# Fifteen of the thirty-one masks of a quantization piece move from VectorE to GpSimd

### Which function is being tuned?

```python
lora_delta = lora_B @ lora_A * (LORA_ALPHA / LORA_RANK)
cb = codebook / jnp.clip(jnp.max(jnp.abs(codebook)), 1e-08)
scale = jnp.exp(scale_log)
wg = (weight + lora_delta).reshape(O, I // GROUP, GROUP)
normalized = wg / scale
thresholds = (cb[:-1] + cb[1:]) * 0.5
idx = jnp.searchsorted(thresholds, normalized, side='left')
quantized = cb[idx]
w = jax.lax.stop_gradient(quantized - normalized) + normalized
w_q = (w * scale).reshape(O, I)
w_eff = w_q + lora_delta
return x @ w_eff.T
```

### Which lines change?

In the five pieces of 256 columns GpSimd makes the 15 masks of the lower chain (`masks`, between its loads for the next piece and the store of this one). Each may be written once the value is ready and the lower copy three places earlier is done. VectorE makes the 15 upper masks, the joining mask and all copies; each lower copy waits for GpSimd's counter `pool_mask`, behind a no-op, and counts two steps, so that the step counter keeps its total. A piece of VectorE then has 56 instructions in place of 71, cut into eight (in the last pass six) equal shares. The two pieces of 384 columns stay as they were.

```diff
+            def masks(g, i):
+
+                n, width = g * NPIECE + i, PIECES[i][1]
+                for j in range(MID - 1):
+                    done = 4 * (j - 3) + 9 if j >= 3 else 3
+                    wait(q_step, n * QSTEPS + (QSTEPS + done))
+                    nc.gpsimd.tensor_scalar(q_mask[:, 2 * (j % 3), 0:width], q_value[:, 0:width], thr[:, j + 1:j + 2],
+                                            None, ALU.is_gt).then_inc(pool_mask, 1)
+
...
                 for i in range(5):
                     fetch_after(g, last, i)
+                    masks(g, i)
                     finish(g, last, i)
...
-            def piece_steps(n, width):
+            def piece_steps(n, width, by_pool=None):
...
+                def mask_made(i, done):
+                    def run():
+                        dve.wait_ge(q_step, n * QSTEPS + (done + QSTEPS))
+                        dve.wait_ge(pool_mask, by_pool * (MID - 1) + (i + 1))
+                        dve.nop(nofuse=True)
+                    return run
+
-                def take(chain, i, before=None):
+                def take(chain, i, before=None, counts=1):
...
+                if by_pool is not None:
+                    above(1, 0, counted[0])
+                    for i in range(MID - 1):
+                        before = counted[0]
+                        if i + 1 < MID - 1:
+                            above(1, i + 1, before - (i > 0))
+                        take(0, i, mask_made(i, before), counts=2)
+                        take(1, i)
+                else:
+                    above(0, 0, counted[0])
+                    above(1, 0, 0)
+                    for i in range(MID - 1):
+                        if i + 1 < MID - 1:
+                            above(0, i + 1, 0)
+
+                            above(1, i + 1, counted[0] - 1)
+                            take(0, i)
+                        else:
+                            take(0, i, settle())
+                        take(1, i)
...
-                for run in steps[QSTEPS * k // of:QSTEPS * (k + 1) // of]:
+                for run in steps[len(steps) * k // of:len(steps) * (k + 1) // of]:
                     run()
...
-                    steps = piece_steps(g * NPIECE + i, 256)
+                    steps = piece_steps(g * NPIECE + i, 256, g * 5 + i)
```

More of the change, by code:

```diff
@@ L163, in build @@
         q_scale_loaded = sem("q_scale_loaded")
+        pool_mask = sem("pool_mask")
         q_ab_rounded, q_ab_split = sem("q_ab_rounded"), sem("q_ab_split")
@@ L834, in _, with add @@
             nc.vector.reciprocal(e_recip, e_scale).then_inc(scale_ready, 1)
-            def piece_steps(n, width):
+            def piece_steps(n, width, by_pool=None):
                 delta, w, acc = q_delta[:, 0:width], q_value[:, 0:width], q_acc[:, 0:width]
-                steps = []
-                def add(make, after=None, before=None):
-                    at = len(steps)
+                steps, counted = [], [0]
+                def add(make, after=None, before=None, counts=1):
+                    at = counted[0]
                     need = at if after is None else after
@@ L850, in run @@
                             dve.wait_ge(q_step, n * QSTEPS + (need + QSTEPS))
-                        make().then_inc(q_step, 1)
+                        make().then_inc(q_step, counts)
                     steps.append(run)
+                    counted[0] += counts
                 def inputs():
@@ L877, in take @@
                     add(lambda: nc.vector.copy_predicated(target, q_mask[:, 2 * (i % 3) + chain, 0:width],
-                                                          code_of.to_broadcast([P, width])), after=0, before=before)
+                                                          code_of.to_broadcast([P, width])), after=0, before=before,
+                        counts=counts)
                 def settle():
-                    at = len(steps)
+                    at = counted[0]
                     def run():
@@ L911, in piece_steps @@
                     before=lambda: dve.wait_ge(piece_stored, n + 1))
-                assert len(steps) == QSTEPS
+                assert counted[0] == QSTEPS
                 return steps
             def share(steps, k, of):
-                for run in steps[QSTEPS * k // of:QSTEPS * (k + 1) // of]:
+                for run in steps[len(steps) * k // of:len(steps) * (k + 1) // of]:
                     run()
```

### Where does the old version spend its time?

One profiled execution on the slowest core, in us unless ns is written; L12 is line 12 of the kernel. 1 busy time (PEld: TensorE's weight loads), 2 busy tenths in 40 slices (PEclk: granted clock), 3 DMA queues, 4 the chain that ended last, 5 costly groups with the idle time before them and its releaser, 6 DMA issues.

```text
span 1781.9 us, 28161 instructions
## 1 busy us (share of the span) xinstructions
PE 1755.5 (99%) x8192; PEld 1466.2 (82%) x8192; DVE 1505.7 (85%) x2964; ACT 648.3 (36%) x815; POOL 155.6 (9%) x292
## 2 busy tenths in 40 slices
PE   6999999999999999999999999999999999999999
PEld 5788888888888888888888888888888888888887
DVE  5798997988898898987998998987999898896554
ACT  4433334324433334224433344224433343222321
POOL 4000000110000000010000001011000010000000
PEclk9899999999999999999999999999999999999999
DMA  7655543554555544454555545454444445445553
GB/s 213 191 175 180 164 135 132 180 173 130 193 178 170 157 150 146 167 165 149 185 170 174 163 120 179 155 167 146 158 154 144 141 129 182 152 144 193 188 189 101
DMA packets 161520, 288.87 MB, mean 162 GB/s; under 512 B 17938, under 2 KB 99490, under 8 KB 161074
## 3 DMA queue, kind: packets, MB, share of 16 engines
q1 hardware_dynamic: 149010, 256.96, 43.8%
q0 software_dynamic: 12448, 31.33, 7.0%
HBM read 266.91 MB, written 44.11 MB: 175 GB/s over the span
## 4 chain that ended last, share of the span: by engine, by line
PE 95%; DMA 2%; DVE 2%; SPq 1%; issue 1%; ACT 0%; DVEq 0%; ACTq 0%
PE gate_ps L1127 9%; PE gate_ps L1129 9%; PE gate_ps L1128 9%; PE up_ps L1127 8%; PE up_ps L1129 8%; PE up_ps L1128 8%; PE t_wide L1127 6%; PE out_ps L1127 6%; PE t_wide L1129 6%; PE t_wide L1128 6%; PE out_ps L1129 6%; PE out_ps L1128 6%; PE gate_ps L1157 2%; PE up_ps L1157 2%; PE t_wide L1242 1%; PE gate_ps L1242 1%
## 5 line engine op out<-in xcount | busy, mean ns | idle before, releaser
L559 ACT ACTIVATE w_hi<-w_raw 128x1024 fp32r<-128x1024 f32 x320 | 341.9, 1069 | 825.2 <-PE up_ps L1129 242.5
L764 DVE TENSOR_TENSOR w_lo<-w_raw,w_hi 128x1024 fp32r<-128x1024 f32 x300 | 366.7, 1222 | 129.2 <-ACT w_hi L559 125.6
L877 DVE COPY_PREDICATED room<-q_mask,code_ps 128x256 f32<-128x256 uint8 (+1 forms) x840 | 361.2, 480 | 2.9
L1127 PE MATMUL gate_ps<-x_both,w_hi 128*128 128x512 f32 (+1 forms) x712 | 282.8, 397 | 9.0 <-DVE x_both L771 9.0
L1129 PE MATMUL gate_ps<-x_both,w_lo 128*128 128x512 f32 (+1 forms) x712 | 279.4, 392 | 0.0
L1128 PE MATMUL gate_ps<-x_both,w_hi 128*128 128x512 f32 (+1 forms) x712 | 279.0, 392 | 0.0
L871 DVE TENSOR_SCALAR q_mask<-room,thr 128x256 uint8<-128x256 f32 (+1 forms) x840 | 271.8, 365 | 4.1 <-issue 3.4
L1127 PE MATMUL up_ps<-x_both,w_hi 128*128 128x512 f32 x672 | 262.7, 391 | 0.2 <-DVE w_lo L764 0.2
L1129 PE MATMUL up_ps<-x_both,w_lo 128*128 128x512 f32 x672 | 262.3, 390 | 0.0
L1128 PE MATMUL up_ps<-x_both,w_hi 128*128 128x512 f32 x672 | 262.2, 390 | 0.0
L1127 PEld LDWEIGHTS gate_ps<-x_both,w_hi 128*128 128x128 f32 x712 | 135.2, 190 | 35.5 <-DVE x_both L771 9.3
(11 more groups left out here) (163 smaller groups left out, 2398.7 us busy)
## 6 DMA issues: line engine op xcount, KB each, us to landing
w_raw<-w_in SPq DMA_DIRECT2D x268, 512.0 KB, 3.6
b_raw<-bgu_gathered SPq DMA_DIRECT2D x261, 128.0 KB, 2.5
w_raw<-weff_scratch SPq DMA_DIRECT2D x32, 512.0 KB, 4.1
bgu_gathered<-bgu_in SPq DMA_DIRECT2D x32, 352.0 KB
x_scratch<-x POOLq DMA_DIRECT2D x32, 256.0 KB, 4.0
out<-x SPq DMA_DIRECT2D x31, 256.0 KB, 2.6
ad_gathered<-ad_in SPq DMA_DIRECT2D x32, 192.0 KB
w_raw<-ad_gathered SPq DMA_DIRECT2D x12, 512.0 KB, 3.3
```

Source lines behind the costliest of these rows:

```text
L559: return nc.scalar.activation(dst, src, ACT.Copy)
L764: done = nc.vector.tensor_tensor(by_tile(w_lo, c % SLOTS), raw_by_tile(c, last), f32(by_tile(w_hi, c % SLOTS)), ALU.subtract)
L877: add(lambda: nc.vector.copy_predicated(target, q_mask[:, 2 * (i % 3) + chain, 0:width], code_of.to_broadcast([P, width])), after=0, befor ...
L1127: mm(out_ap, w_hi_ap, m_hi, start=start, stop=False)
```

### What were the times without the change?

| what | before |
|---|---|
| time, median of three runs | 1784.68 us (1784.13 to 1785.88) |
| time of the profiled execution | 1783.46 us |
| its span | 1781.9 us |
| TensorE (PE) busy | 1755.5 us, 99% |
| VectorE (DVE) busy | 1505.7 us, 85% |
| ScalarE (ACT) busy | 648.3 us, 36% |
| GpSimd (POOL) busy | 155.6 us, 9% |
| chain that ended last | PE 95%, DMA 2%, DVE 2% |
| longest waits of PE | 9.0 us at the start for x_both; 7.1 us (4 times) for t_gu; 5.2 us (4 times) for b_stack |

### What was predicted before the run?

TensorE was taken as the bound, about 47.2 us a pass; VectorE's 37.7 + 1.5 + 3 + 3 = 45 us fits inside, so the time stays at 1785.5 us, 8 times in 10 between 1781 and 1840.

### What happened to the run time?

The edit cost 1.1% of the run time.

The changed kernel took 1804.37 us (median of four runs, 1801.91 to 1808.09) against 1785.28 us for the kernel before in the same runs: a ratio of 1.0109, 95% interval 1.0089 to 1.0129, about 19 us slower. The profiled execution has a span of 1800.3 us, 18.4 us more than before.

The account below looks back on a forecast made before the run.

Parts of the forecast that it names:

- TensorE sets the pace, and 104 us less of masks on VectorE buys slack and no time: Five-piece loop: TensorE busy all 100 of 100 us; 15 masks of 346 ns leave VectorE in each of 20 passes.
- A mask takes GpSimd about 1 us: GpSimd's masks of 256 columns: about 1 us each, estimated from 0.24 us for an undisturbed operation on 64 columns.
- Each lower copy waits for GpSimd and carries a no-op, 0.1 us each, 1.5 us a pass: VectorE's 15 lower copies a pass: new cost of an estimated 0.1 us each, 1.5 us a pass.
- The first mask comes late, behind a store's wait and six issues of loads, and VectorE stands 2 to 3 us a pass: VectorE's second share: ready at 599.49, GpSimd free near 600.7 after six load issues, third mask near 603.7; 2 to 3 us standing.
- Average work of VectorE, 45 of 47.2 us a pass, tells whether TensorE is fed: Five-piece loop: VectorE needs 37.7 + 1.5 + 3 + 3 = 45 us of a 47.2 us pass, so TensorE stays fed.
- The strongest way to a slower kernel, GpSimd's masks stretching to 2.5 us: GpSimd: 15 stretched masks plus some 13 us of loads and stores make 50 us a pass; end at about 1845 us.
- 3 us a pass for the two engines in each other's way: VectorE beside GpSimd in each pass: 3 us more, a guess from GpSimd rows of 0.24 to 1.22 us.
- within 0.2%: Whole kernel: time stays within 0.2%, chance 0.50; slower had 0.43, faster by over 0.2% had 0.07.

### Why was the prediction right in its range and wrong in its likeliest case?

The main cause of the 19 us lost is that in the fifth pass of each group VectorE stands about 8 us (8.3 us in three groups, 7.8 us in the fourth) for GpSimd's first mask, in its own queue ahead of the splits that TensorE needs. With the first three masks moved ahead of GpSimd's store wait and loads the kernel took 1784.0 us against 1785.3 us before; with GpSimd's masks in the first four passes of a group only, 1784.9 us; with waits of 6.0 us put into the fifth passes of the kernel before, and no mask on GpSimd, it took 1810.8 us.

- **TensorE sets the pace, and 104 us less of masks on VectorE buys slack and no time:** right as to the time. When the late first mask was repaired, all 300 masks stayed on GpSimd and the time was that of before (ratio 0.9994, 0.9984 to 1.0004). The slack was smaller than forecast: VectorE's busy time fell by 40.8 us (1505.7 to 1464.9), not 104, for the 300 masks left to it were busy for 130.2 us where all 600 had been busy for 183.9.
- **A mask takes GpSimd about 1 us:** right. It took 1.064 us on average, 0.92 us in the middle case.
- **Each lower copy waits for GpSimd and carries a no-op, 0.1 us each, 1.5 us a pass:** too much. VectorE was idle 64.6 us ahead of the copies in the whole kernel, 57.4 of them in waits for masks; the 7.2 us left are under 0.4 us for each of the twenty passes.
- **The first mask comes late, behind a store's wait and six issues of loads, and VectorE stands 2 to 3 us a pass:** the mechanism was right, and its size for the first four passes too (3.19 us in the pass from 597 us on; with only those four passes on GpSimd, 1.8 us a time). This is the step that failed, because one ordinary pass was taken for all twenty. The fifth pass cuts the piece into six shares in place of eight. Its first share has nine steps and already holds the first lower copy, so VectorE comes to it right behind its first two masks, and not only after the four other operations (a split, a product and two more splits) that lie between in an ordinary pass. It stood 8.3 us there. The cut is in the code that the change calls (`elif k < 6: share(steps, k, 6)`), and was not read into the sum.
- **Average work of VectorE, 45 of 47.2 us a pass, tells whether TensorE is fed:** that was the wrong test for this wait. In the first four passes it holds: VectorE was busy 160.78 of 185 us, 41 us a pass, and nothing is lost (875 matmuls of TensorE against 877). But the 8 us of the fifth pass come in one piece, and VectorE had been busy for 95% of that pass already: 241 matmuls against 264 in the first group, 4.8 us.
- **The strongest way to a slower kernel, GpSimd's masks stretching to 2.5 us:** not what happened. GpSimd kept up once it had begun, and waited itself 210.0 us for VectorE's copies.
- **3 us a pass for the two engines in each other's way:** it exists, but is smaller and harmless. VectorE's masks went from 346 to 434 ns, 1.3 us for the 15 of a pass. Copies stayed at 439 ns. The Trainium skill, "SBUF — State Buffer", section "Who interferes with whom", says that a VectorE tensor_scalar can enter modes in which it takes the port pair that it shares with GpSimd, and that an instruction with at most one SBUF input outside those modes does not contend with GpSimd. By that rule the masks can stretch and the copies, with a mask in SBUF and a code in PSUM, should not, and this trace agrees.

The measured 1804.37 us lies inside the stated range (1781 to 1840); "within 0.2%" had the larger chance, 0.50 against 0.43 for slower, and lost it by the fifth pass. That the range held is in part luck: it reached so far up for masks of GpSimd that stretch to 2.5 us, which did not come, and not for a long wait in one pass of five.

### What carries over to other kernels?

Moving work to an idle engine that runs its queue in order puts it behind that engine's other waits; look at what stands ahead of the first piece of it (here a store's completion and six load issues) before adding up what it costs. Read every variant of a loop that the change enters, above all a last pass with other cuts: an average slack of a few microseconds a pass doesn't cover one wait of eight in the pass that is packed tightest. If the offload saves an engine that isn't the limit, the best repaired form is worth nothing, as here.

### What did the runs show of the hardware that was not expected?

In two of the four fifth passes of the changed kernel the granted clock of TensorE fell for a few microseconds behind its waits. Busy times by stretch of the changed kernel, late in the fifth pass of the second group, and below them the same place in the first group:

```profile
680.00:685.00 5.00, 3.98 (x18) 2.97 (x16) 4.91 (x8) 1.82 (x3) 0.00 (x0) 1.00 0.00 1
685.00:690.00 5.00, 4.77 (x18) 3.94 (x19) 4.50 (x12) 2.85 (x4) 0.00 (x0) 0.66 0.58 184
690.00:695.00 5.00, 4.63 (x25) 3.68 (x24) 4.94 (x6) 3.14 (x4) 1.14 (x2) 1.00 0.41 124
...
285.00:290.00 5.00, 3.71 (x21) 3.10 (x21) 4.57 (x10) 2.75 (x4) 0.00 (x0) 1.00 0.38 106
290.00:295.00 5.00, 3.18 (x15) 2.33 (x13) 4.83 (x8) 3.76 (x4) 1.15 (x2) 1.00 0.38 132
```

In the second group TensorE was busy 3.98 of 5 us, and in the next 5 us the clock was 0.66 of full, a mix of its two levels (2.4 and 1.2 GHz); 18 matmuls took 4.77 us of busy time there, and 25 took 4.63 us in the stretch behind it. The third group shows the same (3.74 of 5 us, then 0.66). In the first group TensorE was busy less, 3.71 and 3.18 of 5 us, and in the fourth 3.10, and the clock stayed at 1.00; what decides whether it falls is not shown here. In the kernel before with only a wait of 6 us put into each fifth pass, it fell further in the first group:

```profile
285.00:290.00 5.00, 1.77 (x9) 1.77 (x9) 4.94 (x9) 2.70 (x3) 0.00 (x0) 0.78 0.10 33
290.00:295.00 5.00, 5.00 (x14) 3.95 (x15) 4.62 (x11) 2.87 (x4) 0.57 (x2) 0.54 0.46 151
295.00:300.00 5.00, 5.00 (x28) 4.25 (x27) 4.94 (x6) 1.62 (x2) 0.53 (x1) 1.00 0.53 174
```

So a wait of TensorE can cost more than the idle time that the list of waits names: the waits for b_stack grew by 13.5 us in the changed kernel, TensorE's busy time by 5.9 us for the same 8192 matmuls. The groups tell them apart in part. The four fifth passes lost 5.0, 5.1, 5.1 and 2.9 us, with waits for b_stack of 4.2, 2.5, 2.7 and 2.1 us: where the clock stayed at 1.00, 0.8 us is left over, and where it fell, 2.6 and 2.4 us. A mean of 0.66 over 5 us is 3.4 us at the lower level, of which half, 1.7 us, is lost against full speed. By this estimate the clock cost about 1.7 us in each of these two groups, some 3.4 us of the 19; no run has the waits without it.
